# Half tiles of a mixture-of-experts kernel: weight addresses worked out eight at a time, and three smaller moves

## The edit

Before each of the eight column blocks of a half tile's first product, a loop asks for the eight weight addresses (two halves, two D chunks, two parts) in a row; before each block of its second product, the four W2 addresses. The register instructions that work an address out are then placed there, and the products use the registers. Down of tile 0 moves from step 17 to step 16, behind that step's own up. `route_rest` moves from the middle of step 4k+1's GELU work to the end of step 4k on VectorE. The down sum of tile 131 goes to the bank `psa`, so that it waits for the last `amax` and not for VectorE's read of tile 130.

```diff
+        def y_bank(tile):
+            return psa[:].rearrange("p (h d) -> p h d", h=2) if tile == NF - 1 else psy
...
-                if part == 1 and st.at(GROUP + 1, GRAPHS):
-                    route_rest(st, GROUP + 1)
...
                     full_tiles(Chain(st, GROUP, TOP + SOFT + PLACE))
+                    route_rest(st, GROUP)
...
-                        ins = dve.scalar_tensor_tensor(res[:, slot, h:h + n], psy[:, h:h + n], 1 / (HS * WS),
+                        ins = dve.scalar_tensor_tensor(res[:, slot, h:h + n], y_bank(st.t - off)[:, h:h + n], 1 / (HS * WS),
...
+            def up_address(experts_of, h, k, dc, c):
+                return w_block(experts_of[h], k, dc * DFF + c * P, P)
+            def up_addresses(tile, c):
+                for h in range(len(parts_of(tile))):
+                    for dc in range(DC):
+                        for k in range(2):
+                            pe.lower_ap(up_address(experts[tile], h, k, dc, c), for_matmul_weights=True)
+            def down_addresses(tile, c):
+                for e in experts[tile]:
+                    for k in range(2):
+                        pe.lower_ap(w_block(e, 2 + k, c * D, D))
...
+            def down_block(tile):
+                slot = tile % 2
+                if tile == 0:
+                    pe.wait_ge(w_lo, 2 * E)
+                    pe.wait_ge(w_lo_act, 2 * E)
+                elif tile == NF - 1:
+                    pe.wait_ge(amax_done, GRAPHS)
+                else:
+                    pe.wait_ge(y_read, tile)
+                for c in range(FC):
+                    if c % 2 == 0:
+                        pe.wait_ge(h_done, FC // 2 * tile + c // 2 + 1)
+                    halves = halves_of(tile)
+                    if tile >= WHOLE:
+                        down_addresses(tile, c)
...
+                            ins = pe.matmul(y_bank(tile)[:, h, :],
...
                             pe.wait_ge(gelu_done, st.val(off, 1, FC, c + 2 - FC))
+                        if st.t - off >= WHOLE:
+                            up_addresses(st.t - off, c)
...
-                off = LAG + 1
-                if st.at(off, NF):
...
+                if st.t == LAG:
+                    down_block(0)
+                if st.at(LAG + 2, NF - 1):
+                    down_block(st.t - LAG - 1)
```

More of the change, by code:

```diff
@@ L1043, in whole_list @@
                 pe.matmul(ps_list, ones[0:E, 0:1], entries[:], start=True, stop=True).then_inc(list_psum, 1)
+            def down_block(tile):
[13 more added lines that the diff above has]
+                        down_addresses(tile, c)
+                    mats = [[w_block(e, 2 + k, c * D, D)
+                             for k in range(2)] for e in experts[tile]]
+                    for n, (k, kw) in enumerate(((0, 0), (1, 0), (0, 1))):
+                        for h in range(halves):
+                            ins = pe.matmul(y_bank(tile)[:, h, :],
+                                            hidden[:, slot, k, c * SLOTS + h * P:c * SLOTS + (h + 1) * P],
+                                            mats[h % len(mats)][kw],
+                                            start=c == 0 and n == 0 and h == 0, stop=c == FC - 1 and n == 2 and h == halves - 1)
+                ins.then_inc(y_psum, 1)
             def body(st):
```

## The program it belongs to

```python
# x: (128 graphs, 128 nodes, 256), adj: (128, 128)
A = einsum('od,bdn->bon', adj, ln(x)); C = A + b[None, :, None]
x = x + max over m of relu(A[:, :, None, :] + (C - A)[:, :, :, None])   # graph layer
# mixture of experts on all 16384 tokens of ln(x'), E = 8, K = 2, D = 256, DFF = 1024
probs = softmax(ln(x') @ Wr + br); topk_p, topk_i = top_k(probs, 2)
pos  = running count of each expert over tokens; keep = pos < cap       # cap = 5120
h = gelu(expert_in @ W1[e] + b1[e]);  expert_out = h @ W2[e] + b2[e]
x = x' + sum over the two experts of a token of w_norm * expert_out
```

## Baseline

| | before |
|---|---|
| median of 3 runs | 1592.63 us (1590.62 to 1594.18) |
| profiled execution: time, span | 1592.63 us, 1590.9 us |
| PE busy (matmul) | 1535.5 us, 97% of the span |
| PEld busy (weight loads) | 1332.9 us, 84% |
| DVE / ACT / POOL busy | 63% / 63% / 53% |
| chain that ended last | PE 92%, DVE 2%, DMA 2%, issue 2%, ACT 1% |
| lines of that chain | L983 up (`ps_all`) 44%, L1117 down (`psy`) 43% |
| granted TensorE clock, span | 0.99 |

### Its profile

One profiled execution on the slowest core, in us unless ns is written; L12 is line 12 of the kernel. 1 busy time (PEld: TensorE's weight loads), 2 busy tenths in 40 slices (PEclk: granted clock), 3 DMA queues, 4 the chain that ended last, 5 costly groups with the idle time before them and its releaser, 6 DMA issues.

```text
span 1590.9 us, 50021 instructions
## 1 busy us (share of the span) xinstructions
PE 1535.5 (97%) x14511; PEld 1332.9 (84%) x14511; DVE 1002.6 (63%) x3594; ACT 995.2 (63%) x2205; POOL 844.5 (53%) x796
## 2 busy tenths in 40 slices
PE   5679999999999999999999999999999999999995
PEld 2358888888888888888888888888888888888884
DVE  6876667667676666766666666676676666543332
ACT  7776666666666666666666666666666666455552
POOL 2635665655555566565555556666555555532222
PEclk9899999999999999999999999999999999999998
DMA  8855655566655566665555567565655645532322
GB/s 297 274 148 105 116 116 113 112 110 112 100 115 99 110 119 113 116 113 110 108 103 112 99 113 119 110 119 105 117 103 109 109 92 101 103 56 42 43 39 25
DMA packets 335463, 175.96 MB, mean 111 GB/s; under 512 B 248496, under 2 KB 324848, under 8 KB 335088
## 3 DMA queue, kind: packets, MB, share of 16 engines
q1 hardware_dynamic: 274560, 86.75, 28.7%
q0 software_dynamic: 50160, 69.24, 24.2%
q10 hardware_dynamic: 10496, 16.78, 3.1%
HBM read 35.93 MB, written 87.60 MB: 78 GB/s over the span
## 4 chain that ended last, share of the span: by engine, by line
PE 92%; DVE 2%; DMA 2%; issue 2%; ACT 1%; POOL 0%; POOLq 0%; SPq 0%; DVEq 0%; ACTq 0%
PE ps_all L983 44%; PE psy L1117 43%; PE psa L983 2%; DMA out<-res,tok 1%; PE ps_all L1032 1%; PE psl L983 1%; DMA w_bytes<-in_L_ffn_W 0%; ACT w_bytes L513 0%; PE pss L1043 0%; DMA records<-rec,dest 0%; PE pss L1038 0%; ACT xta L551 0%; DVE amax L967 0%; POOL records L453 0%; DMA xt<-records 0%
## 5 line engine op out<-in xcount | busy, mean ns | idle before, releaser
L983 PE MATMUL ps_all<-xt,w_bytes 128*128 128x256 f16 (+1 forms) x6816 | 735.6, 265 | 3.7 <-DMA xt<-records 3.5
L476 POOL DMA_INDIRECT out<-res,tok x263 | 424.3, 1613 | 579.8 <-DVE res L928 468.7
L1117 PE MATMUL psy<-w_bytes,hidden 128*128 x6312 | 711.1, 273 | 1.2 <-DVE res L917 1.1
L983 PEld LDWEIGHTS ps_all<-xt,w_bytes 128*128 x6816 | 638.5, 98 | 81.7 <-issue 6.5
L1117 PEld LDWEIGHTS psy<-w_bytes,hidden 128*128 128x128 f16 x6312 | 609.3, 98 | 75.6 <-issue 1.7
L942 DVE SCALAR_TENSOR_TENSOR hidden<-h,hidden 128x512 f16<-128x512 f32 x528 | 341.8, 689 | 444.5 <-ACT hidden L601 443.5
L587 ACT ACTIVATE h<-ps_all,b_col 128x256 f32<-128x256 f32 (+1 forms) x1136 | 432.3, 459 | 234.9 <-PE ps_all L983 171.0
L453 POOL DMA_INDIRECT records<-rec,dest x256 | 269.3, 1052 | 99.9 <-issue 78.6
L601 ACT ACTIVATE hidden<-h 128x512 f16<-128x512 f32 x528 | 306.3, 641 | 0.0
L555 ACT ACTIVATE shift<-amax,gb_col 128x1 f32<-128x1 f32 x128 | 37.7, 294 | 176.3 <-DVE amax L967 176.3
L445 POOL TENSOR_SCALAR var_eps<-mv 128x1 f32<-128x1 f32 x128 | 120.0, 938 | 49.3 <-DVE mv L641 49.0
(11 more groups left out here) (138 smaller groups left out, 755.7 us busy)
## 6 DMA issues: line engine op xcount, KB each, us to landing
xin<-in_x SPq DMA_DIRECT2D x64, 256.0 KB, 3.5
out<-xin SPq DMA_DIRECT2D x128, 128.0 KB, 2.3
w_bytes<-in_L_ffn_W ACTq DMA_DIRECT2D x14, 1024.0 KB, 6.1
out<-res,tok POOLq DMA_INDIRECT x263
records<-rec,dest POOLq DMA_INDIRECT x256, 2.8
xt<-records SPq DMA_TRANSPOSE x142, 4.1
hidden<-in_L_ffn_W ACTq DMA_DIRECT2D x2, 1024.0 KB, 6.1
meta<-records SPq DMA_DIRECT2D x121, 9.0 KB, 3.3
```

The costliest lines, as they stand in the source:

```text
L476: pool.indirect_dma_start(out=out, out_offset=bass.IndirectOffsetOnAxis(ap=tok[:, st.slot(off, 8), h:h + 1], axis=0), in_=res[:, slot, h, ...
L983: ins = pe.matmul(psum, a, b, start=n == 0, stop=n == len(parts) - 1)
L1117: ins = pe.matmul(psy[:, h, :], hidden[:, slot, k, c * SLOTS + h * P:c * SLOTS + (h + 1) * P], mats[h % len(mats)][kw], start=c == 0 and n ...
```

## A guess before measuring

TensorE was taken to bound nearly the whole span (97% busy). From 1592.6 us, 18 for the half tiles' addresses and 1.5 for the head were subtracted, giving 1573.1; predicted 1573 us, range 1567 to 1584.

## Measured

New time over old: 0.9952, so close to no change.

| | before | after |
|---|---|---|
| median of 5 runs | 1593.08 us (1590.62 to 1594.18) | 1584.45 us (1583.36 to 1588.18) |
| ratio, with 95% interval | | 0.9952 (0.9939 to 0.9965) |
| profiled execution: time, span | 1592.63, 1590.9 us | 1588.18, 1586.3 us |
| PE / PEld busy | 1535.5 / 1332.9 us | 1514.6 / 1320.9 us |
| instructions in the profile | 50021 | 49271 |

A forecast was written before the change was run, and what follows sets the result against it.

The forecast's parts named there:

- the one on the routing stage: Moving the routing stage changes VectorE's order, but VectorE is busy in only 63% of the span: counted as nothing.
- the strongest one to a slower end: Routing stage pushes the read of psy past the next down block's start: 1 us in 32 groups, about 1605 us; slower 0.04.
- The addresses: Half tiles' up blocks: eight addresses in a row pay the register wait once, 1.8 us per tile, 18 us over ten.
- the bound set by TensorE: Half tiles' up column block: 0.65 us if TensorE's own pace takes over, otherwise 0.71 us.
- the column block before: Half tiles' up column block in the kernel before the change: taken as 0.90 us.
- The head: Down of tile 0 fills part of the 3.46 us wait for tile 1's rows but waits for GELU: 1.5 us saved.
- The end: Tile 131's block and its separate bank save nothing, because the last output DMA waited for the DMA before it.

## Afterwards

### Why the prediction was wrong

**The main cause of the outcome.** Working out the half tiles' addresses in a row gained 22.1 us by itself (1569.52 against 1591.61 us), and moving the last routing stage to the end of every fourth step lost 17.0 us by itself (1608.59 us). With both, the kernel became only 8.6 us faster; with the routing stage put back in the changed kernel it took 1570.11 us, 14.3 us less than the change. The two parts alone add up to a gain of 5.1 us, which agrees with 8.6 within the scatter: single executions of the changed kernel lie 4.8 us apart. The other two moves, tile 0's second product one step earlier and the separate bank for the last sum, show no gain: the kernel that has them beside the addresses took 1570.11 us, the one without them 1569.52.

**The step that failed** is the one on the routing stage (the last part of VectorE's routing work for a group of four graphs, which the change moved ahead of VectorE's read of the second product's sum `psy`): "VectorE is busy in only 63% of the span, so there is room, and I count nothing". The share is an average; the room has to be read at the place, and the trace of the kernel before has it. VectorE's timeline, one group: its read of `psy` in the step behind the group's end, then the first and last instruction of the routing stage where it stood before the change:

```profile
731.45 0.69 DVE L917 SCALAR_TENSOR_TENSOR res<-psy,b_bc 128x512 f32<-128x512 f32 x1
...
735.43 0.17 DVE L756 TENSOR_SCALAR r_keep<-r_pos 128x32 f32<-128x32 f32 x1
...
737.57 0.15 DVE L771 CAST dest<-s_d 128x4 int32<-128x4 f32 x1
```

And TensorE's next down block (the second product of a tile), which overwrites `psy`:

```profile
733.84 5.41 PE L1117 MATMUL psy<-w_bytes,hidden 128*128 x48
```

The read ended at 732.14 and the block started at 733.84: 1.7 us of room. The stage takes 2.3 us (735.43 to 737.72). Put ahead of the read it overshoots by 0.6 us, as an estimate from these rows. After the change the stage stood from 742.28 to 744.55, the read from 745.42 to 746.11, and TensorE waited 0.37 us for it; over the loop the waits were 0.32 to 0.73 us, once 1.4, 13.3 us in 27 times. The prediction named this way as the strongest one to a slower end, at 1 us in each of 32 groups, but gave a slower end a chance of 0.04 and the waits no term in the sum; 27 waits of half a microsecond came. With the stage moved alone they were 28 and 13.9 us, most of the 17.0 us lost. Where the stage had stood before, the same 2.3 us cost TensorE nothing: no down block waited there.

A likely reason why VectorE has so little room at this place is that it starts late there. In every fourth step ScalarE loads a table for Exp and another to return to Gelu, here in the trace after:

```profile
731.21 1.28 ACT L571 ACT_TABLE_LOAD   x1
732.51 0.23 ACT L571 ACTIVATE r_E<-r_D 128x32 f32<-128x32 f32 x1
732.75 1.28 ACT L591 ACT_TABLE_LOAD   x1
```

so VectorE's work on `hidden` began after 3.35 us of idling for ScalarE, and the 10 us from there to the end of the read of `psy` had one gap of 1.16 us. This is read from the trace and not shown by a run: none took the table loads away. The Trainium skill, "ScalarE: Activation LUTs", section "What ACT_TABLE_LOAD costs", gives 1283 ns for a table load, which the trace bears out with 1.28 us; the 1380 ns of drain that it adds are not seen here, where each load starts 0.01 us after the activation before it and the next activation 0.02 us after the load's end.

**The addresses: right in direction, too small, and for a wrong reason.** The forecast took an address's 0.06 us as an instruction of 0.032 us and a wait for the register just written, to be paid once for eight, and so 1.8 us a tile, 18 us in all. When each address was worked out singly a whole column block ahead of its use, three products still took 0.22 us and up blocks (the first product of a tile) 7.3 us to the next block: no such wait. A single register instruction between matmuls of 128 columns cost its 0.05 to 0.08 us in both places where it was tried, right ahead of the load that uses it and a column block ahead. In the same blocks the last column block, which had none between its products, took 0.67 us. In a row the eight became two merged instructions of 42 to 98 ns, and the blocks fell to 5.36 us to the next, 55.8 ns a product, at a granted clock of 1.00 (the level of 2.4 GHz). No run parts what the merging gained from what came of no longer standing between matmuls. The Trainium skill, "TensorE: Matmul & The Clock Gate", section "Wait — 56ns, not 53.3ns?", gives 55.8 ns as the gap between products of 128 columns at the full clock, and the trace agrees with it. The forecast had 0.65 us a column block as the bound set by TensorE, and measured it is 0.67. The term that was too small is the column block before: a forecast of 0.90 us, although the block of 7.76 us that it read gives 0.97 for each of eight, and 0.92 to 0.98 us measured over the ten tiles. So the gain was 2.0 to 2.5 us a tile in place of 1.8, and the whole stretch of half tiles became 26.2 us shorter in the changed kernel, against the 18 forecast for the ten tiles of two halves.

**The head: 1.5 us forecast, none came.** Moving tile 0's down block ahead of tile 1's up block removed TensorE's 3.46 us wait for tile 1's rows and put a wait of 3.42 us for tile 0's GELU results in its place. In both kernels the block behind that idle ran slowly (6.98 us before and 7.07 after in place of 5.40, with a mean granted clock of 0.77 and 0.76, between the levels of 1.2 and 2.4 GHz), and in both the third up block started 22.2 us after the first (96.78 to 118.94, and 100.53 to 122.74).

**The end: right.** That tile 131's block and the separate bank for its sum save nothing was forecast, and no gain shows. The block became 0.65 us shorter and the bank took away the 1.11 us wait of the last down block, but the stretch from TensorE's end to the end of the span grew from 15.5 to 18.3 us, since the output DMAs follow one another: the last five of the change start 4.5 to 4.9 us apart, each released by the one before it. The last one shows it:

```profile
1578.86 1.54 POOL L480 DMA_INDIRECT out<-res,tok  x1 [2.93 <-DMA out<-res,tok]
```

With the addresses alone changed TensorE ended 24.8 us earlier (1550.6 against 1575.4) while the span shrank by 23.3 (1567.6 against 1590.9), so the work behind TensorE's end took back 1.5 us of the gain.

### What to carry to other kernels

An engine's busy share says nothing of the room at one place: before a stage moves on an in-order engine, read from the trace the distance between the last instruction that will stand behind it and the work that waits for that instruction, and compare it with the stage's length. Where matmuls are short and their operands are addressed by registers, look at the gaps between weight loads with and without a register instruction; work out the addresses in a row, so that they stand ahead of the matmuls and not between them, rather than only early. Time a change of several parts part by part: here one part gained 22 us, one lost 17 and two did nothing that shows, and the best of them alone beat the whole by 15 us.

### What the runs showed of the hardware that was not expected

Eight address computations in a row on TensorE appear as two merged register instructions (42 to 98 ns each) where nearly all were single ones of 32 ns before (62 of them and two of 42 ns in one block of 64 addresses), while single ones between matmuls lengthened the gap between weight loads from 0.03 to 0.08 or 0.11 us even with no use of the result close by. Between a whole tile's products of 256 columns, 109 ns apart, the same single instructions added nothing that shows: its up blocks took 5.40 us, and the half tiles' down blocks took 5.40 us with either form.
